# An audio tower with routed experts: a first table of tiles after six of eight groups, one buffer of token rows, weight halves made during the convolution

## What was changed

- A first table is made after six groups, of the full tiles of 512 rows that the experts have by then, 12 of them at most; the expert phase begins with these. A second table, for all that is left, is made after the last group. In both, the per-partition values are spread over all partitions by one matmul with a matrix of ones. The weights of the first four tiles are loaded during the last steps of attention.
- Tiles 0 to 11 need the scatters of the first six groups alone; the scatters of the other two may end later, after the steps, and GpSimd's adds come behind them.
- One buffer holds the rows of all tokens. The normed rows are copied into it by a DMA for each sequence, in place of ACT's copy and of its copy to a staging buffer.
- Routing of a group takes 5 steps instead of 8, and the scatters are spread evenly, 4 a step, beginning in step 5 of the group's own 8.
- The input comes in 8 parts instead of 4. The first five experts' weights are split by ACT and DVE between chunks of the convolution, GpSimd does one more before the batch norm, and ten during the steps.

The core of the diff:

```diff
+EARLY_GROUPS = 6
+EARLY_TILES = 12
...
+X_PARTS = 8
+SPLIT_CHUNKS = (7, 9, 10, 12, 13)
+BEFORE_BN = SPLIT_FIRST + 1
...
-        when = {i: (i,) for i in range(1, R)}
+        when = {0: (1,), 1: (2,), 2: (3,), 3: (4, 5), 4: (6, 7)}
...
+def early_table(g, v, at):
+
+    return is_group(g, EARLY_GROUPS - 1) and v == at
...
+    group, part = (g, v - 5) if v >= 5 else (g - 1, v + 3)
+    per = SCATTERS // R
+    return [(group, part * per, (part + 1) * per)] if 0 <= group < ROUTES else []
...
+            with eng.Fori(1, EARLY_TILES // ROWS) as i:
                 for u in range(ROWS):
                     tile(i * ROWS + u, u)
-            eng.wait_ge(table_ready, 1)
+            if late is not None:
+                late()
+            eng.wait_ge(table_ready, 2)
+            with eng.Fori(EARLY_TILES // ROWS, SURE_TILES // ROWS) as i:
+                for u in range(ROWS):
+                    tile(i * ROWS + u, u)
...
+            for e in range(SPLIT_FIRST):
+                sp.dma_start(raw_early[:, e, :], expert_w[e, :, :]).then_inc(early_in, 16)
...
+            def step(n, u, g, v):
+                i = n - LN_FIRST
+                if i % 2 == 1 and 0 <= i < 2 * (EXPERTS - BEFORE_BN):
+                    store_halves(BEFORE_BN + i // 2)
+                if ok(n - 6):
+                    b = n - 6
+                    if b == 0:
+                        sp.wait_ge(early_split, SPLIT_FIRST)
+                    sp.wait_ge(xn2_ready, b + 1)
+                    sp.dma_start(rows[:, b, 0:D], xn2[:, b % 2, :]).then_inc(row_landed[b % 2], 16)
+                    if b % R == R - 1:
+                        sp.wait_ge(h1_done, b + 1)
+                        sp.dma_start(out_b[:, b - R + 1:b + 1, :], resid[:, b - R + 1:b + 1, :]).then_inc(resid_out, 16)
+
+            def route(g, v):
+                if early_table(g + 1, v, R - 1):
+                    sp.wait_ge(tables, 1)
+                    sp.dma_start(out[N_TOK:N_TOK + TILE, :].rearrange("(p s) d -> p s d", s=SUB),
+                                 pad_rows[:, :, 0:D]).then_inc(resid_out, 16)
+                if early_table(g - 1, v, 1):
+                    sp.wait_ge(table_ready, 1)
+                    for k in range(4):
+                        sp.wait_ge(early_out[k], 32 if k == 0 else 16)
+                    sp.wait_ge(split_out[0], 16 * stores_of(EXPERTS, 0))
+                    sp.wait_ge(split_out[1], 16 * stores_of(EXPERTS, 1))
+                    sp.wait_ge(h_ready, BATCH)
+                    for t in range(ROWS):
+                        load_weights(t, t)
+            steps(sp, step, route, unrolled=True)
+
+            sp.wait_ge(scattered[0], 16 * SCATTERS * EARLY_GROUPS + 16)
+            for t in range(ROWS):
+                load_rows(t, t)
+            sp.wait_ge(row_ends_ready, 1)
             for e in range(EXPERTS):
                 end = sp.value_load(ends_i[0:1, e:e + 1], min_val=UNUSED + e * CAP, max_val=UNUSED + e * CAP + N_TOK)
                 sp.dma_start(routed[ds(end, TILE), :].rearrange("(p s) c -> p s c", s=SUB),
                              pad_rows[:]).then_inc(pads_in, 16)
 
-            sp.wait_ge(table_ready, 1)
-
             def load_tile(t, u):
-                e = sp.value_load(tile_e_i[0:1, ds(t, 1)], min_val=0, max_val=EXPERTS - 1)
-                row = sp.value_load(tile_row_i[0:1, ds(t, 1)], min_val=0, max_val=UNUSED + EXPERTS * CAP)
-                if since(t, SLOTS):
-                    sp.wait_ge(down_done, (t - (SLOTS - 1)) * HC)
-                if isinstance(t, int) and t == 0:
-
-                    sp.wait_ge(split_out[0], 16 * EXPERTS // 2)
-                    sp.wait_ge(split_out[1], 16 * EXPERTS // 2)
-                if isinstance(t, int) and t == 2:
-
-                    sp.wait_ge(h_ready, BATCH)
-                sp.dma_start(w_slots[u % SLOTS][:].rearrange("p h n -> p (h n)").bitcast(F32),
-                             halves_w[ds(e, 1), :, :].rearrange("e p n -> p (e n)")).then_inc(weights_in[u % SLOTS], 16)
                 if since(t, ROWS):
-                    sp.wait_ge(x_done, t - (ROWS - 1))
-                    sp.wait_ge(ids_ready, t - (ROWS - 1))
-                if isinstance(t, int) and t == 0:
-
-                    sp.wait_ge(pads_in, 16 * EXPERTS)
-                    sp.wait_ge(scattered[0], 16 * SCATTERS * (ROUTES - 2) + 16)
-                    sp.wait_ge(scattered[1], 16 * SCATTERS * 2)
-                sp.dma_start(x_rows[:, u, :, :], routed[ds(row, TILE), :].rearrange("(p s) c -> p s c", s=SUB)).then_inc(rows_in[u], 16)
-            tiles(sp, load_tile, lambda t, u: load_tile(t, u % ROWS))
+                    load_weights(t, u)
+                    load_rows(t, u)
+
+            def late():
+                sp.wait_ge(pads_in, 16 * EXPERTS)
+                sp.wait_ge(scattered[1], 16 * SCATTERS * (ROUTES - EARLY_GROUPS))
+            tiles(sp, load_tile, lambda t, u: load_tile(t, u % ROWS), late)
...
+            pool.wait_ge(early_split, SPLIT_FIRST)
+            pool.memset(rows[:, :, ROW_ID + 1:ROW], 0.0).then_inc(rows_link, 1)
+            pool.iota(rows[:, :, ROW_ID], pattern=[[SEQ, BATCH]], base=0, channel_multiplier=1,
+                      allow_small_or_imprecise_dtypes=True).then_inc(rows_link, 1)
+
+            for e in range(SPLIT_FIRST, BEFORE_BN):
...
                 if first == 0:
-                    pool.wait_ge(stage_x, g + 1)
-                    pool.wait_ge(stage_ready, g + 1)
+                    pool.wait_ge(row_landed[0], 16 * (g + 1) * R // 2)
+                    pool.wait_ge(row_landed[1], 16 * (g + 1) * R // 2)
+                    pool.wait_ge(rows_link, 2)
+                    pool.wait_ge(slots_out, g + 1)
                     mark(g)
-                k = stage_buffer(g)
                 for i in range(first, end):
                     pool.indirect_dma_start(
-                        out=routed, out_offset=bass.IndirectOffsetOnAxis(ap=slots[k][:, i:i + 1], axis=0),
-                        in_=stages[k][:, i % R, :], in_offset=None).then_inc(scattered[k], 16)
+                        out=routed, out_offset=bass.IndirectOffsetOnAxis(ap=slots[:, g, i:i + 1], axis=0),
+                        in_=rows[:, g * R + i % R, :], in_offset=None).then_inc(scattered[0 if g < EARLY_GROUPS else 1], 16)
+
+            done = [0]
 
             def route(g, v):
                 for some in scatters_of(g, v):
                     scatter(*some)
-            steps(pool, step, route)
+                    done[0] = some[0] * SCATTERS + some[2]
+            steps(pool, step, route, unrolled=True)
+            for g in range(ROUTES):
+                first = max(done[0] - g * SCATTERS, 0)
+                if first < SCATTERS:
+                    scatter(g, first, SCATTERS)
...
+            def spread_out(k, columns):
+                pe.wait_ge(spread_ready, k)
+                pe.matmul(table_ps[:, 0:columns], ones_f[:], spread[:].rearrange("p k n -> p (k n)")[:, 0:columns],
+                          start=True, stop=True).then_inc(spread_done, 1)
...
+                if c in SPLIT_CHUNKS:
+                    e = SPLIT_CHUNKS.index(c)
+                    act.wait_ge(early_in, 16 * SPLIT_FIRST)
+                    if e >= 4:
+                        act.wait_ge(early_out[e % 4], 16)
+                    nc.scalar.activation(w_early[e % 4][:, 0, :], raw_early[:, e, :], ACT.Copy).then_inc(early_hi, 1)
...
+                    dve.wait_ge(early_hi, e + 1)
+                    nc.vector.tensor_tensor(w_early[e % 4][:, 1, :], raw_early[:, e, :], w_early[e % 4][:, 0, :].bitcast(F32),
+                                            ALU.subtract).then_inc(early_split, 1)
...
-                if ok(n - 6):
-                    need(act, xn2_ready, n - 6)
-                    act.wait_ge(tables, 1)
-                    nc.scalar.activation(xn_all[0:SEQ, ds((n - 6) * D, D)], xn2[:, (u - 6) % 2, :], ACT.Copy).then_inc(row_ready, 1)
-
-            def rows_to_stage(b):
-
-                act.wait_ge(row_ready, b * R + R)
-                stage_free(act, b)
-                nc.scalar.activation(stages[stage_buffer(b)][:, :, 0:D],
-                                     xn_all[0:SEQ, ds(b * (R * D), R * D)].rearrange("p (b d) -> p b d", d=D),
-                                     ACT.Copy).then_inc(stage_x, 1)
...
+                if early_table(g, v, 5):
+                    early_tiles()
+                if early_table(g, v, 7):
+                    tables_of(1, 0, EARLY_TILES)
...
+            def to_rows(g):
+
                 dve.wait_ge(slots_ready, g + 1)
                 dve.wait_ge(tables, 1)
-                stage_free(dve, g)
-                nc.vector.tensor_tensor(stage[:, :, ROW_W:ROW_ID].rearrange("p b (g e) -> p b g e", e=PER_GROUP),
+                nc.vector.tensor_tensor(rows[:, ds(g * R, R), ROW_W:ROW_ID].rearrange("p b (g e) -> p b g e", e=PER_GROUP),
```

(122 more changed lines are left out.)

192 lines of the change are left out of this document (108 added, 84 removed).

## What the kernel has to compute

```python
y = relu(conv(x)); y = (y - mean) * rsqrt(var + EPS) * gamma + beta        # over batch and time
h = y + attention(layernorm(y))                                           # 8 heads of 16, rotary positions
xf = layernorm(h).reshape(-1, D)
tw = _routing_weights(xf, Wr, br, Wgate, bgate)                            # at most 4 of 16 are not zero
for e in range(E):
    h_e = silu(xf @ W1[e]) * (xf @ W3[e])                                  # 128 -> 512
    out = out + tw[:, e:e + 1] * (h_e @ W2[e])                             # 512 -> 128
return h + out
```

## The kernel as it stood

| | |
|---|---|
| time, median of 3 runs | 1032.32 us (1031.5 to 1032.72) |
| the profiled execution | 1031.12 us, span 1029.4 us |
| busy | PE 761.1 (74%), DVE 719.5 (70%), ACT 605.6 (59%), POOL 681.8 (66%) us |
| 520 to 600 us | PE 5.99, DVE 32.86, ACT 4.31, POOL 62.69 us of 80 |
| 800 to 900 us | PE 100.00, DVE 82.66, ACT 63.02, POOL 76.72 us of 100 |

### Profiler output for the unedited kernel

One profiled execution on the slowest core, in us unless ns is written; L12 is line 12 of the kernel. 1 busy time (PEld: TensorE's weight loads), 2 busy tenths in 40 slices (PEclk: granted clock), 3 DMA queues, 4 the chain that ended last, 5 costly groups with the idle time before them and its releaser, 6 DMA issues.

```text
span 1029.4 us, 18756 instructions
## 1 busy us (share of the span) xinstructions
PE 761.1 (74%) x4740; PEld 568.9 (55%) x4740; DVE 719.5 (70%) x2182; ACT 605.6 (59%) x1576; POOL 681.8 (66%) x703
## 2 busy tenths in 40 slices
PE   6968888787777887867511000999999999999980
PEld 2335555665555665645410000788888788888760
DVE  1258999999797987958654400688887888888851
ACT  1239988798788987867600000666665666666640
POOL 2777555127777676768777776077767867766755
PEclk9979999899899998988855555899999999999985
DMA  9787553302112121212113732688888888888833
GB/s 214 290 306 277 185 192 147 101 2 65 47 49 56 37 61 38 67 37 68 49 48 80 247 109 70 279 247 234 228 221 235 245 233 219 227 242 244 231 40 26
DMA packets 63042, 154.23 MB, mean 150 GB/s; under 512 B 11971, under 2 KB 40636, under 8 KB 55932
## 3 DMA queue, kind: packets, MB, share of 16 engines
q1 hardware_dynamic: 28716, 124.79, 35.1%
q0 software_dynamic: 34256, 28.68, 16.0%
HBM read 90.54 MB, written 62.84 MB: 149 GB/s over the span
## 4 chain that ended last, share of the span: by engine, by line
PE 37%; POOL 27%; DVE 15%; issue 12%; DMA 4%; ACT 3%; SPq 2%; DVEq 1%; POOLq 0%; ACTq 0%
POOL routed L628 21%; PE scores_ps L783 3%; PE scores_ps L785 3%; PE pt_ps L783 3%; PE pt_ps L785 3%; PE scores_ps L784 3%; PE pt_ps L784 3%; DMA w_raw<-expert_w 3%; DVE row_low L1029 3%; DVE xn L1051 2%; POOL rstd L609 2%; PE dve_ps L813 2%; PE o_ps L785 2%; PE o_ps L783 2%; PE o_ps L784 2%
## 5 line engine op out<-in xcount | busy, mean ns | idle before, releaser
L628 POOL DMA_INDIRECT routed<-stage,slots x256 | 269.3, 1052 | 76.2 <-issue 76.2
L652 POOL DMA_INDIRECT out<-resid,out_ids x152 | 247.4, 1627 | 49.2 <-issue 48.9
L930 ACT ACTIVATE hid_hi<-resid 128x512 fp32r<-128x512 f32 x152 | 96.1, 632 | 103.2 <-DVE resid L1293 103.2
L869 ACT ACTIVATE probs<-scores_ps,row_low 121x121 f32<-121x121 f32 x512 | 136.3, 388 | 3.4 <-DVE row_low L1029 3.2
L1293 DVE TENSOR_TENSOR resid<-resid,pt_ps 128x512 f32<-128x512 f32 x152 | 104.3, 686 | 42.0 <-PE pt_ps L785 37.8
L1260 DVE TENSOR_TENSOR hid_lo<-resid,hid_hi 128x512 fp32r<-128x512 f32 x152 | 105.4, 693 | 31.5 <-ACT hid_hi L930 27.5
L949 ACT ACTIVATE resid<-scores_ps 128x512 f32<-128x512 f32 x152 | 90.5, 595 | 36.3 <-PE scores_ps L785 34.9
L898 ACT ACTIVATE v_heads<-act_ps,bv_heads,head_mask 128x121 f32<-128x121 f32 x256 | 99.4, 536 | 0.0
L720 PE MATMUL o_ps<-probs_t,v_tok 121*32 121x121 f32 x1024 | 43.9, 292 | 65.7 <-DVE att L1022 63.9
L797 PE MATMUL act_ps<-ident,xn_all 128*128 128x128 f32 x156 | 24.2, 279 | 79.4 <-DMA xn_all<-routed 79.4
L607 POOL TENSOR_TENSOR var_eps<-mv,eps_t 121x2 f32<-121x2 f32 (+1 forms) x73 | 15.3, 209 | 100.8 <-DVE mv L1016 93.6
(11 more groups left out here) (195 smaller groups left out, 2139.1 us busy)
## 6 DMA issues: line engine op xcount, KB each, us to landing
w_slot<-halves_w SPq DMA_DIRECT2D x39, 1536.0 KB, 6.6
halves_w<-w_slot SPq DMA_DIRECT2D x16, 1536.0 KB, 6.0
w_raw<-expert_w SPq DMA_DIRECT2D x16, 768.0 KB, 7.6
xn_all<-routed SPq DMA_DIRECT2D x39, 296.0 KB, 7.0
routed<-pad_rows SPq DMA_DIRECT2D x16, 296.0 KB, 3.5
routed<-stage,slots POOLq DMA_INDIRECT x256, 2.6
out<-resid SPq DMA_DIRECT2D x8, 484.0 KB
conv_in<-x_t SPq DMA_DIRECT2D x7, 500.0 KB, 10.0
```

The source lines that it names most:

```text
L628: pool.indirect_dma_start(out=routed, out_offset=bass.IndirectOffsetOnAxis(ap=slots[k][:, i:i + 1], axis=0), in_=stages[k][:, i % R, :], i ...
L652: pool.indirect_dma_start(out=out, out_offset=bass.IndirectOffsetOnAxis(ap=out_ids[:, u % ROWS, s:s + 1], axis=0), in_=y_rows[:, u % ROWS, ...
L869: ex = nc.scalar.activation(probs[:, u % 2, h, :], scores_ps[0:SEQ, h // 4, (h % 4) * SEQ:(h % 4 + 1) * SEQ], ACT.Exp, bias=row_low[:, u % ...
L930: nc.scalar.activation(hid_hi[:, c, :], hid[:, c % 2, :], ACT.Copy).then_inc(hid_hi_done, 1)
```

## Measured

Faster: a run takes 3.7% less time than it did.

The changed kernel takes 993.34 us (median of 4 runs, 990.79 to 998.0) against 1031.91 us before; the ratio is 0.9631, with an interval of 0.9594 to 0.9667. The profiled execution took 990.79 us with a span of 989.0 us. Two executions further down, one of the kernel that holds the first tiles back (1025.87 us) and one of the kernel that waits at every tile (1086.7 us), were over 1.5% above the fastest of the same kernel and are left out of the medians.

The account below looks back on a forecast made before the run. The prediction took GpSimd to bound the kernel: scatters ending at 603 us, 383 us of adds and 5 us more gave 991 us of span, 994 us of time, range 966 to 1016 us.

Parts of the forecast that it names:

- What set the end: End of the kernel: GpSimd, not TensorE, sets it, at 991 us of span and 994 us of time.
- TensorE's earlier start: Attention to expert phase: last logits at 538 us, first tile near 561 us, 81 us earlier, not all of which stays.
- The scatters' end: After the steps: the remaining scatters run to about 603 us; only then can GpSimd start its adds.
- 51 us for eight steps: Attention steps: with four scatters a step, eight steps with a group's scatters take 51 us instead of 57.9.
- 48 scatters left: When the steps end: 48 scatters remain, 1.32 us each, with a short wait for the last group's slots.
- some steps earlier: Start of the scatter phase: scattering begins some steps earlier; no time was given for it.
- The adds: GpSimd in the expert phase: adds with landings and issue take 383 us after the scatters end.
- 361 us of before: GpSimd's adds before: 247.4 + 49.2 + 14.2 us, 40.6 us of landings and 10.0 us of issue.
- eight more changes of expert: Expert phase: two passes over the experts add about eight changes, 22 us.
- 2.7 us: GpSimd's adds: cost of each landing at a change of expert, from 40.6 us at about 15 changes.
- 383 + 5: After the scatters' end: 383 us of adds and 5 us more, giving 991 us of span.
- The start came out even: Kernel start: should come out even, since the convolution's own pace bounds it.

## Looking back

### Why the prediction was right, and which of its steps were not

**What set the end was named rightly: GpSimd, not TensorE.** The prediction said that GpSimd's scatters would end near 603 us, that its adds would follow and take 383 us, and that the time would be 994 us. It was 993.34 us, against 1031.91 us before (ratio 0.9631, 0.9594 to 0.9667). Before, the first add came 30.9 us after the last scatter, since no tile could begin before all 256 scatters had landed. Now tiles are finished by then, and the gap is 1.4 us. That is one half of the gain. The other: the scatters begin 27.5 us earlier (203.0 instead of 230.5 us), as routing takes five steps instead of eight. These two, 57 us, with 2.6 us from a shorter scatter phase, less 19.1 us that the adds take longer, are the 40.4 us by which the span fell. Runs show both: with the scatters begun four steps later the kernel took 1015.14 us, 22 us more, with the scatters' end and the first add both 25.5 us later; with the first tiles held back until all scatters had landed it took 1013.71 us, 20 us more, though the first tile came 76.5 us later. The first add came 31.3 us later there, the adds then took 8.3 us less, and the time went with that. With half of the adds left out it took 954.02 us, and TensorE was busy 99 to 100% of 700 to 900 us; in the changed kernel it is busy 90 to 96%.

**TensorE's earlier start was sized too small, and it hardly matters.** The prediction put the last logits at 538 us and the first tile at 561 us; they came at 519.1 and 537.9 us. VectorE waits 33.1 us for output rows at the fifth tile, and later TensorE is held up again and again, so that of the 104 us at the first tile 41 are left at the last (its input is converted at 956.6 instead of 998.0 us). A first table of 4 tiles instead of 12 gave 986.97 us: the last eight of the twelve buy nothing, taken with the four changes of expert that they add.

**The scatters' end was right by two misses that offset each other.** The prediction took 51 us for eight steps with a group's scatters in the changed kernel, instead of the 57.9 us that it read off one group of the kernel before. That group is the longest one: from the first marker to the sixth, 230.07 to 503.67 us, a group's turn took 54.7 us on average, and in the changed kernel 53.1 us (202.49 to 521.04 us over six). So the steps got shorter by 1.6 us in eight, not by 7. The logits came early mostly in the last two groups, from the 57th sequence's to the last in 35.4 us instead of 50.3 us: before, the last groups' scatters were packed seven to a step, which made steps of 10.1 us (GpSimd's layer-norm work at 523.91 and then at 533.99 us); now no step has more than four, and the rest is done after the steps. The prediction counted 48 scatters left at 538 us; the trace has 65 left at 519.1 us. A later start of the count and fewer scatters gave 603 us where 607.6 was measured. The term that really carried this part, the first scatter's 27.5 us, stood in the prediction only as "some steps earlier" and without a number. The phase from first to last scatter is nearly the same, 406.2 and 403.6 us; starting from it would have given the end in one step.

**The adds: the sum was nearly right, its parts were not.** The prediction took 361 us of before and put 22 us on it, for eight more changes of expert, each with a wait for a landing of 2.7 us. By the routing of the inputs there are seven more changes, 22 instead of 15. The 2.7 us were a misreading: it divides 40.6 us by 15, but the 40.6 us are 23 waits, and seven of them (8.5 us) end 0.9 to 1.0 us after VectorE's last rows of the tile, so they were waits for TensorE's tile. A landing cost 2.0 us before. Counted by themselves, the waits for landings were 17 and 35.3 us before and are 23 and 70.1 us now. The growth of 34.8 us is not the predicted 22: six more waits (before, one of the 17 fell on a tile without a change) are some 12 us of it, and four of the 23 are 6.7 to 7.2 us long, 28.2 us together, some 20 us more than at 2.0 us each. Against that, the 15.3 us in which GpSimd waited for TensorE's rows before (8.5 us, and 6.8 us at one late tile) are gone, a term that the prediction left inside its 361 us. 34.8 less 15.3 is 19.5 us, and from first to last add it is 19.1 us more (373.8 us instead of 354.7). With 7.2 us to the end that is 381 us; the prediction had 383 + 5. So a landing too dear, too few long ones and a wait that was not taken off nearly cancel, and the scatters' end came 4.6 us after the 603 us of the prediction: that the time was met within 1 us is luck, on top of a chain that was right.

**What makes some landings long.** At each of the four, a 1536 KB weight load was issued at most 1.6 us after the start of the tile's last add. With those loads cut to 192 KB the landings took 45.2 us, none over 3.5 us, and the kernel 966.9 us. With a wait forced at every tile the kernel took 1068.08 us: 14 of 37 waits were 6.6 to 7.2 us long, each with a load issued 0.6 to 1.7 us after the start of the last add, and 23 were 1.8 to 2.3 us. So two passes over the experts made more waits, and the meetings with weight loads made some of them long. They show in the time since GpSimd has no slack.

In the changed kernel's profile the queue of GpSimd's adds and scatters and the queue of SyncE's loads both take their share of the same 16 DMA engines, 16.6% and 37.5% of the span. The Trainium skill, page "DMA: Bandwidth & Descriptors", section "Queues, rings and completion order", says that a completion increment is a strongly ordered write, which lands only after every earlier write of that DMA engine, across its queues. By that rule an add's landing waits for packets of a weight load that stand ahead of it, and the trace agrees: a wait of 7.12 us where a load was issued 1.0 us after the add's start, while the add was still being worked on, and none over 3.43 us with small loads. The runs do not tell this ordering from plain sharing of the engines.

The wait is not in the add's own duration: the adds' median is 1550 ns in the changed kernel and 1549 ns in the one before, though the landings differ. The Trainium skill, page "Perfetto Trace Analysis", section "DMA Instruction — SWDGE (GPSIMD)", says that the profiled end of such an instruction is the end of its descriptor generation and not of the data's movement. The trace agrees: the add at 667.24 us is over after 1.54 us and GpSimd waits for its landing until 675.90 us.

**The start came out even, as said.** The first sequence's normalised columns begin at 59.96 us instead of 61.16 us, so with the weights split on ScalarE and VectorE and with the finer input parts it came 1.2 us earlier; which of the two did it was not tried.

**What stays open.** Whether 4 early tiles beat 12: 986.97 against 993.34 us, with ratios to before whose intervals overlap. Whether a long landing comes from the ordering of the completions or from the engines' being shared. And why some landings at which no load was issued so near still took 2.2 to 3.2 us instead of 1.9.

### What to carry to other kernels

When a phase boundary is opened so that one engine can start early, add up the whole chain of the engine that works on both sides of it: here GpSimd's scatters and adds were back to back, and of TensorE's 104 us only the 59.6 us by which the first add moved, less 19.1 us of longer adds, reached the end. Look at how many buffers stand between the two engines; four tiles of output rows bound the head start, whatever the table offered. Take the mean over all groups, not one pair of rows, for the length of a repeated stretch, and size the start of the chain before its rate. Before a sum of waits is divided by a number of events, count the waits in it, and see for each what came last: seven of 23 here were put down to a landing and were waits for another engine.

### What the runs showed of the hardware that I had not expected

An indirect add of 128 rows takes GpSimd 1.55 us (median 1549 to 1551 ns) before and after the change, with half of the adds and with small loads alike, but the wait for its landing is about 1.9 us where nothing disturbs it and about 7 us where a 1536 KB load is issued 0.1 to 1.7 us after the start of a tile's last add. There is little between: with a wait forced at every tile, 14 waits were 6.6 to 7.2 us and 23 were 1.8 to 2.3 us, and a load issued 1.69 us after the add's start made a long one where one issued 1.72 us after it did not. With a first table of 4 tiles some loads came before the last add, by 0.6 to 2.6 us, and those waits were 8.6 to 4.3 us, the shorter the earlier the load. Cutting the loads to an eighth made the kernel 26 us faster.
